# Modulation in four column groups, and eight tiles normalised while its weights load

## The chip, the cores and the metric

The kernel runs on one Trainium2 chip, on all 8 cores, each with its own share of the batch and with no exchange between them. Each core has five engines with programs of their own: TensorE (PE, matmuls; PEld is its weight load), VectorE (DVE), ScalarE (ACT), GpSimd (POOL) and SyncE (SP, which here only starts transfers). They share SBUF; TensorE writes PSUM, which has eight banks of 128 partitions by 512 float32. The metric is the device time of the slowest core in microseconds (us).

## What is computed

One layer of an adaptive-norm block on `x` of shape (16, 2048, 1024), float32, with 16 condition vectors `c`; a core has two of the 16 sequences.

```
mod = (silu(c) @ wmod)  ->  sa, ca, ga, sb, cb, gb          (each 16 x 1024)
ga = sign(ga) * max(|ga|, 0.25);   gb likewise
h = layernorm(x) * (1 + ca) + sa
x = x + ga * causal_mean(h)               # mean over all earlier tokens and itself
h = layernorm(x) * (1 + cb) + sb
x = x + gb * sum over the 2 best of 8 experts of  weight_e * (h @ W_e.T + b_e)
```

The router's logits are `h @ gate_w.T`, softmaxed; each token goes to its two best experts with their probabilities as weights.

## The kernel before, in words

**Tiles.** A core's 4096 tokens are 32 tiles of 128 rows, 64 rows from each of its two sequences (`NT` = 32). The expert products run over tiles of 128 gathered token slots of one expert, 71 in all (`NB`): 25 pairs in a steady part and 21 at the end.

**Modulation.** `lhsC` holds silu(c), each of the two conditions repeated over 64 columns, so that each result comes out already spread over the 128 partitions. `wmod` (1024 x 6144) comes in 16 transfers of 128 x 3072 through a ring of three slots in `wsl`, the tensor which later holds the expert weights; ScalarE's queue starts 11 of them, SP's 5. For each, TensorE makes six full-width matmuls into six banks (L204). A float32 matmul is two records in the trace. After the first eight transfers VectorE makes `abc` = ga (1 + ca) and `bbc` = ga sa; after the last eight `sbb` = sb, `cb1` = 1 + cb and `gbH` = gb. Only then does the loop over tiles begin.

**A tile.** In the order of its chain: VectorE's statistics of `x` (`stats1`, L390 to L393), ScalarE's root and VectorE's reciprocal (`root`), `spread` (L417 to L419: two triangular matrices scaled by 1/sigma and `xm` = (x - mean) abc), TensorE's `before` (L213: two matmuls with the lower triangle onto running sums in two banks that are never cleared), VectorE's `evict` (L480: sums times 1/(t+1) plus `xb`, where GpSimd's `base`, L757, made `xb` = x + bbc), TensorE's `after` (L222: the rest of the tile's rows onto the running sums, so that each bank then holds the whole sum), SP's `xstore` of the new x, `stats2`, `root`, ScalarE's `norm` (L676), VectorE's `scale` (L468) and GpSimd's `shift` (L763), which give the second `h`; SP's `hstore` of it to `h1s`.

**Routing a tile.** TensorE's `flip` (L235, eight transposes), ScalarE's `copies` (L660), TensorE's `logits` (L245), VectorE's `pick` (L426 to L438, the two best), ScalarE's `expo`, TensorE's `rank` (L253), VectorE's `place` (L446 to L462, positions in the experts' lists), GpSimd's `enlist` (L770, two indirect transfers into the list in DRAM).

**Products.** VectorE's `choose` takes the expert with the most waiting tokens; GpSimd's `slots` (L788) reads list entries, `weights_a` and `weights_b` load an expert's weights, `gather` (L805) fetches 128 rows; TensorE's `turn` (L264) transposes them, ScalarE's `hcopies` brings them to `hT`, `first_half` and `second_half` make the products (L271), VectorE's `finish` (L573, L579) adds the bias and multiplies with the gate, GpSimd's `put` (L846) adds rows to the output.

**Order.** Each engine's program is an order written out by hand; a step `s` treats tile s and its neighbours. The first eight tiles (`LEAD`) and two more steps (`LAG`) run before the first product; from s = 10 on each step holds one tile of routing and two of products, and after tile 32 there are products alone. The waits are on counting semaphores (`Gate` leaves out those that are already met), and transfers of one queue start in the order in which its engine issues them.

## Time and profile before

| | |
|---|---|
| Runs | 1555.12 us median of 3 (1550.53 to 1562.25) |
| Profiled execution, slowest core (core 2) | span 1528.8 us; the cores lie between 1513.5 and 1528.8 |
| What lies around the span | 26.3 us between the profiled span and the median of the runs; the profiled execution has no time of its own beside its span |
| Busy share of the span | PE 90%, VectorE 47%, ScalarE 21%, GpSimd 40% |
| Chain that ended last | PE 42%, DMA 38%, issue 9%, VectorE 5%, GpSimd 4% |
| First expert product | 302.3 us after the span's start |
| DMA | 311 MB, mean 203 GB/s |

The profile is one execution on the chip, read on its slowest core. Busy time counts an engine's instructions; a wait is put down to what released it. The chain that ended last is followed back from the last instruction, at each step to what released it. PEclk is the clock that TensorE was granted: 1.00 is 2.4 GHz, 0.50 would be 1.2 GHz all the time, and a mean between is a mixture of the two. Microseconds count from the span's start.

### The profile page before, as it was taken

To read this page: it belongs to the slowest core of one execution; us is meant where nothing else is said; L and a number is where in the kernel's file an instruction comes from. 1 tells how busy PE (TensorE), PEld (TensorE's weight loads), DVE (VectorE), ACT (ScalarE), POOL (GpSimd) and SP (SyncE) were. 2 spreads that over 40 slices of the span, in tenths; PEclk is the share of its full clock that TensorE was granted. 3 is DMA by queue.
4 is the path that set the end of the run, shared out by engine and by line. 5 is a ranking of instruction groups with operands and counts; after the bars stand their busy time and mean duration, and the time that the engine had idled before them with its cause. 6 is when DMAs were issued, how large, how long until landed. Compare 5 with 4: busy or idle time off the path is not lost.

```text
span 1528.8 us, 14477 instructions; the slowest of 8 cores (1513.5 to 1528.8 us)
## 1 busy us (share of the span) xinstructions
PE 1381.8 (90%) x4120; PEld 686.0 (45%) x4120; DVE 713.6 (47%) x1740; ACT 326.8 (21%) x475; POOL 610.9 (40%) x437
## 2 busy tenths in 40 slices
PE   5794677599999999999999999999999999999996
PEld 2341434245544455544555554555454444444442
DVE  0106777646656555655666556555324322222231
ACT  0001333222222223322222222222221111111110
POOL 0002454444444444444455544544334334343431
PEclk9997767599999999999999999999999999999998
DMA  7873333677888878988888888888778949696344
GB/s 232 262 250 107 112 108 111 191 221 211 217 232 211 231 223 221 237 220 231 233 248 240 230 232 227 233 234 218 215 182 245 266 105 301 171 280 173 68 99 110
DMA packets 55294, 311.09 MB, mean 203 GB/s; under 512 B 14112, under 2 KB 14240, under 8 KB 44448
## 3 DMA queue, kind: packets, MB, share of 16 engines
q0 software_dynamic: 38016, 231.53, 56.7%
q1 hardware_dynamic: 15472, 60.82, 12.6%
q10 hardware_dynamic: 1728, 17.83, 3.7%
q8 instruction: 34, 0.56, 0.2%
q14 instruction: 44, 0.36, 0.1%
HBM read 297.94 MB, written 72.00 MB: 242 GB/s over the span
## 4 chain that ended last, share of the span: by engine, by line
PE 42%; DMA 38%; issue 9%; DVE 5%; POOL 4%; ACT 1%; POOLq 0%; ACTq 0%; DVEq 0%
PE ps L271 29%; DMA slots<-vals,posI 14%; DMA out<-yb,lt 10%; DMA hG<-h1s,lt 7%; PE ps L204 4%; DMA lt<-slots,rowsI 4%; DMA wsl<-wmod 3%; PE ps L213 3%; PE ps L264 2%; DVE xm L419 2%; POOL out L846 2%; PE ps L245 2%; POOL slots L770 1%; PE ps L235 1%; PE ps L222 1%
## 5 line engine op out<-in xcount | busy, mean ns | idle before, releaser
L271 PE MATMUL ps<-wsl,hT 128*128 128x512 f32 x2272 | 1000.1, 597 | 0.9 <-ACT hT L693 0.9
L271 PEld LDWEIGHTS ps<-wsl,hT 128*128 128x128 f32 x2272 | 427.4, 191 | 504.5 <-issue 504.5
L573 DVE TENSOR_TENSOR yb<-ps,wsl 128x512 f32<-128x512 f32 x142 | 98.2, 692 | 446.9 <-PE ps L271 445.5
L846 POOL DMA_INDIRECT out<-yb,lt x71 | 131.7, 1855 | 292.4 <-DVE yb L579 174.9
L788 POOL DMA_INDIRECT lt<-slots,rowsI x71 | 75.5, 1063 | 311.3 <-DMA slots<-vals,posI 283.5
L693 ACT COPY hT<-ps 128x512 f32<-128x512 f32 x142 | 76.6, 588 | 464.4 <-PE ps L264 464.4
L757 POOL TENSOR_TENSOR xb<-xt,bbc 128x1024 f32<-128x1024 f32 x32 | 84.2, 2633 | 134.7 <-DMA xt<-x 115.1
L204 PE MATMUL ps<-wsl,lhsC 128*128 128x512 f32 x192 | 91.3, 637 | 31.3 <-DMA vals<-vals 14.7
L213 PE MATMUL ps<-xm,triR 128*128 128x512 f32 x128 | 76.1, 726 | 47.4 <-DVE xm L419 47.4
L264 PE MATMUL ps<-cst,hG 128*128 128x128 f32 x568 | 76.7, 279 | 38.9 <-DMA hG<-h1s,lt 37.1
L579 DVE TENSOR_TENSOR yb<-yb,Gt 128x1024 f32<-128x1024 f32 x71 | 107.8, 1519 | 7.4
L805 POOL DMA_INDIRECT hG<-h1s,lt x71 | 77.0, 1084 | 49.7 <-DMA lt<-slots,rowsI 25.7
L660 ACT COPY lhsC<-ps 128x512 f32<-128x512 f32 x64 | 34.6, 586 | 288.3 <-PE ps L235 288.2
L561 DVE SCALAR_TENSOR_TENSOR Gt<-gb,lt,t 128x1024 f32<-128x1024 f32 x71 | 91.1, 1283 | 10.9 <-ACT t L684 8.6
L264 PEld LDWEIGHTS ps<-cst,hG 128*128 128x128 f32 x568 | 65.6, 144 | 65.3 <-issue 65.2
L763 POOL TENSOR_TENSOR h<-h,sbb 128x1024 f32<-128x1024 f32 x32 | 76.0, 2374 | 36.7 <-DVE h L468 36.1
L770 POOL DMA_INDIRECT slots<-vals,posI x64 | 65.6, 1024 | 55.4 <-DVE vals L462 38.9
L684 ACT ACTIVATE t<-gb,lt 128x1024 f32<-128x1024 f32 x71 | 82.0, 1156 | 8.5 <-DVE Gt L561 8.5
L667 ACT ACT_TABLE_LOAD x31 | 39.8, 1283 | 184.1 <-DVE nmx L429 184.1
L222 PE MATMUL ps<-xm,loR 128*128 128x512 f32 x128 | 75.6, 722 | 2.0 <-DVE x L480 2.0
L245 PEld LDWEIGHTS ps<-gateT_s,lhsC 128*128 128x128 f32 x512 | 65.5, 202 | 25.5 <-issue 25.5
L204 PEld LDWEIGHTS ps<-wsl,lhsC 128*128 128x128 f32 x192 | 38.7, 205 | 83.0 <-issue 83.0
(97 smaller groups left out, 913.2 us busy)
## 6 DMA issues: line engine op xcount, KB each, us to landing
wsl<-wmod ACTq DMA_DIRECT2D x11, 1536.0 KB, 8.3
xt<-x SPq DMA_DIRECT2D x32, 512.0 KB, 5.6
out<-x SPq DMA_DIRECT2D x32, 512.0 KB, 3.6
h1s<-h SPq DMA_DIRECT2D x32, 512.0 KB, 13.7
wsl<-wmod SPq DMA_DIRECT2D x5, 1536.0 KB, 9.8
lt<-slots,rowsI POOLq DMA_INDIRECT x71, 3.9
hG<-h1s,lt POOLq DMA_INDIRECT x71, 11.7
out<-yb,lt POOLq DMA_INDIRECT x71, 10.9
```

What stands on the lines that cost most here:

```text
L204: ins = mm(ps[j6][:, :], lhsC[:, k * 128:(k + 1) * 128], wsl[:, r * 3072 + j6 * 512: r * 3072 + (j6 + 1) * 512], start=(k == 0), stop=(k = ...
L213: mm(acc[h][:, :], triR[:, s * 128:(s + 1) * 128], xm[:, s * D + h * 512: s * D + (h + 1) * 512], start=(i == 0), stop=True, skip_group_ch ...
L222: ins = mm(acc[h][:, :], loR[:, s * 128:(s + 1) * 128], xm[:, s * D + h * 512: s * D + (h + 1) * 512], start=False, stop=True, skip_group_ ...
L245: ins = mm(pL, hTs[:, k * 128:(k + 1) * 128], gateT[:, k * E:(k + 1) * E], start=(k == 0), stop=(k == KC - 1))
L264: ins = tr(pT[k // 4][:, (k % 4) * 128:(k % 4 + 1) * 128], hG[:, s * D + k * 128: s * D + (k + 1) * 128], idn)
L271: return mm(bank(j, og)[:, :], hT[:, s * D + k * 128: s * D + (k + 1) * 128], wsl[:, w * WS + k * D + og * 512: w * WS + k * D + og * 512 ...
L561: stt(Gt[:, s * D:(s + 1) * D], gb1[:], ltf[:, c:c + 1], t0[:], ALU.mult, ALU.add).then_inc(S["v_G"], 1)
L573: tt(yb[:, o:o + 512], bank(j, og)[:, :], wsl[:, w * WS + 8 * D + og * 512: w * WS + 8 * D + og * 512 + 512], ALU.add).then_inc(sem, 1)
L579: tt(y, y, Gt[:, s * D:(s + 1) * D], ALU.mult).then_inc(sem, 1)
L684: eng.activation(t0[:], gb0[:], AF.Copy, scale=ltf[:, (j % 8) * 4 + 1:(j % 8) * 4 + 2]).then_inc(S["a_t0"], 1)
L757: eng.tensor_tensor(xb[:, s * D:(s + 1) * D], xt[:, s4 * D:(s4 + 1) * D], bbc[:], ALU.add).then_inc(S["g_xb"], 1)
L846: eng.indirect_dma_start(out=out[:, :], out_offset=token(j), in_=yb[:, (j % 3) * D:(j % 3 + 1) * D], in_offset=None, compute_op=ALU.add).t ...
```

## The change

**Modulation.** `lhsC` holds each condition 16 times instead of 64, so a matmul has 32 columns. The weights are laid out anew in DRAM: 12 parts, each the half (512 columns) of one of the six outputs in the order ga, ca, sa, cb, sb, gb, and each 128 x 4096, so one transfer brings all that a half needs. `raw(n)` makes its eight matmuls into the four quarters of one bank, two on each, with four different pieces of the weights; ScalarE copies the bank (`raw_copy`), and `spread_mod(n)`, one matmul with a constant 0/1 matrix `sel2`, sums the four quarters and spreads the two conditions over 128 partitions in bank 7. VectorE and ScalarE turn each half into `abc`, `bbc`, `cb1`, `sbb`, `gbH`. All transfers of it are now on SP's queue, with the tiles' loads between them.

**Tiles.** `xm` becomes `center`: z = (x - mean)/sigma, one `tensor_scalar`, without `abc`; the triangular matmuls use the constant matrices. So sums no longer need the modulation. The second pass is ScalarE's `mean` (sums times 1/(t+1)), VectorE's `weigh` (times `abc`) and `join` (plus `xb`), in place of `evict`.

**Order.** While the weights load, the first eight tiles get their statistics, `center`, `before`, `mean` and `after`, one tile between two parts. When `bbc` is there (`v_b` at 4), GpSimd makes all eight `base`, and VectorE makes `weigh`, `join` and `stats2` of the eight, with ScalarE's root and `norm`. Then a loop of eight steps routes them (`scale`, `shift`, `flip`, `logits`, `pick`, `rank`, `place`, `enlist`); the two halves of gb are made in its second to fourth step. Tiles 8 to 10 follow beside the first gathers, and from s = 10 on the steps are as before except for `center`, `mean`, `weigh` and `join`. For the eight tiles, x and the second `h` lie in `home`, a tensor over the later buffers of the products, and the new x in the unused end of `wsl` and in `hG`. SP's stores of tiles 0 to 4 stand between the transfers of parts 9, 10 and 11.

The diff, cut to its core (the buffers' helpers `X`, `XB`, `X1`, `H1` and `Z` only name places; `half(t, h)` is a column half):

```diff
-    chh = nc.dram_tensor("c", [128, KC * 128], F32, kind="ExternalInput").ap()
+    chh = nc.dram_tensor("c", [128, KC * 32], F32, kind="ExternalInput").ap()
...
-    wmh = nc.dram_tensor("wmod", [D, 6 * D], F32, kind="ExternalInput").ap()
+    wmh = nc.dram_tensor("wmod", [MODS * 128, RING], F32, kind="ExternalInput").ap()
...
-        def mod():
+        def raw(n):
+            r, g = n % 3, n % 2
             pe.wait_ge(S["a_silu"], 1)
...
+            pe.wait_ge(S["d_wm%d" % r], 16 * (n // 3 + 1))
+            if n >= 2:
+                pe.wait_ge(S["a_raw"], n - 1)
+            for k in range(KC):
+                q = 32 * (k % 4)
+                ins = mm(ps[5 + g][q:q + 32, :], lhsC[:, k * 32:(k + 1) * 32],
+                         wsl[:, r * RING + k * HALF:r * RING + (k + 1) * HALF],
+                         start=(k < 4), stop=(k >= 4))
+            ins.then_inc(S["p_raw"], 1)
+        def spread_mod(n):
+            pe.wait_ge(S["a_raw"], n + 1)
+            if n in (1, 2):
+                pe.wait_ge(S["v_ga"], 3 * n - 2)
+                pe.wait_ge(S["a_ab"], n)
+            elif n in (3, 4, 5, 6):
+                pe.wait_ge(S["v_b"], n - 2)
+            elif n in (7, 8, 9, 10):
+                pe.wait_ge(S["a_b"], n - 6)
+            elif n == 11:
+                pe.wait_ge(S["v_ga"], 7)
+                pe.wait_ge(S["a_ab"], 3)
+            mm(ps[7][:, :], sel2, half(rawS, n % 2), start=True,
+               stop=True).then_inc(S["p_bc"], 1)
         def before(i):
-            s = i % 2
-            pe.wait_ge(S["v_xm"], 3 * (i + 1))
+            pe.wait_ge(S["v_z"], i + 1)
             for h in range(2):
...
+                mm(acc[h][:, :], tri, half(Z(i), h), start=(i == 0), stop=True,
                    skip_group_check=True).then_inc(S["p_tri"], 1)
         def after(i):
-            s = i % 2
             for h in range(2):
...
+                pe.wait_ge(S["a_P"], 2 * i + 1 + h)
+                ins = mm(acc[h][:, :], lo, half(Z(i), h),
                          start=False, stop=True, skip_group_check=True)
             ins.then_inc(S["p_lo"], 1)
         def flip(i, turned):
-            s = i % 3
             pe.wait_ge(S["g_h1"], i + 1)
             if i:
...
+        pe.wait_ge(S["d_const"], 16)
+        before(0)
+        for n in range(7):
+            raw(n)
+            after(n)
+            spread_mod(n)
+            before(n + 1)
+        raw(7)
+        after(7)
+        spread_mod(7)
+        raw(8)
+        spread_mod(8)
+        raw(9)
+        spread_mod(9)
+        for s in range(1, LEAD + 1):
+            flip(s - 1, 0)
+            if s >= 2:
+                rank(s - 2)
+            if s == LEAD:
+                before(LEAD)
+            logits(s - 1)
+            if 2 <= s <= 3:
+                raw(8 + s)
+                spread_mod(8 + s)
+        after(LEAD)
+        rank(LEAD - 1)
+        before(LEAD + 1)
+        after(LEAD + 1)
+        flip(LEAD, 0)
+        before(LEAD + 2)
+        logits(LEAD)
+        after(LEAD + 2)
+        rank(LEAD)
+        turn(0, LEAD + 1)
+        for s in range(LAG, LAG + NU):
             u = s - LAG
             b = 2 * u
...
+        def sa_half(n):
+            h = n % 2
+            ve.wait_ge(S["p_bc"], n + 1)
+            tt(half(bbc, h), ps[7][:, :], half(gbH, h), ALU.mult).then_inc(S["v_b"], 1)
...
+        def center(i):
+            s = i % 2
+            if i >= 2:
+                ve.wait_ge(S["p_lo"], i - 1)
+            ve.wait_ge(S["v_rs1"], i + 1)
+            ts(Z(i), X(i), mv1[:, 2 * s:2 * s + 1], rs1[:, s:s + 1],
+               ALU.subtract, ALU.mult).then_inc(S["v_z"], 1)
+        def weigh(i):
+            ve.wait_ge(S["v_b"], 4)
+            ve.wait_ge(S["a_P"], 2 * (i + 1))
+            tt(X1(i), X1(i), abc[:], ALU.mult).then_inc(S["v_m"], 1)
+        def join(i):
+            ve.wait_ge(S["g_xb"], i + 1)
+            ve.wait_ge(S["v_m"], i + 1)
+            tt(X1(i), X1(i), XB(i), ALU.add).then_inc(S["v_x1"], 1)
...
+            ve.wait_ge(S["a_b"], 4)
+            tt(H1(i), H1(i), cb1[:], ALU.mult).then_inc(S["v_mul"], 1)
...
-        mod()
-        for s in range(-2, LAG + NU):
+        init()
+        stats1(0)
+        stats1(1)
+        inv1(0)
+        center(0)
...
+        inv1(5)
+        center(5)
+        sa_half(4)
+        stats1(7)
+        inv1(6)
+        center(6)
+        sa_half(5)
+        inv1(7)
+        center(7)
+        weigh(0)
+        for i in range(LEAD):
+            join(i)
+            stats2(i)
+            if i + 1 < LEAD:
+                weigh(i + 1)
+            inv2(i)
+        scale(0)
+        scale(1)
+        for s in range(1, LEAD + 1):
+            if s + 1 < LEAD:
+                scale(s + 1)
+            if s >= 2:
+                place(s - 2)
+            if s == 5:
+                stats1(LEAD)
+            if s == 6:
+                inv1(LEAD)
+                center(LEAD)
+                stats1(LEAD + 1)
+            if s == 7:
+                inv1(LEAD + 1)
+            pick(s - 1)
+            if 3 <= s <= 4:
+                gb_half(7 + s)
+        place(LEAD - 1)
+        choose(0)
+        weigh(LEAD)
+        center(LEAD + 1)
...
+        inv1(LEAD + 2)
+        inv2(LEAD)
...
+            gates(b)
+            if s < NT - 1:
+                center(s + 1)
             if s + 2 < NT:
...
-            if 2 <= s <= LEAD:
-                place(s - 2)
+            if s < NT - 1:
+                weigh(s + 1)
+                join(s + 1)
+            if s + 2 < NT:
+                inv1(s + 2)
             if s < NT:
...
+        def raw_copy(n):
+            ac.wait_ge(S["p_raw"], n + 1)
+            if n >= 2:
+                ac.wait_ge(S["p_bc"], n - 1)
+            eng.copy(half(rawS, n % 2), ps[5 + n % 2][:, :]).then_inc(S["a_raw"], 1)
...
+        def mean(i):
+            if i >= LEAD + 2:
+                ac.wait_ge(S["d_xs%d" % (i % 2)], 16 * (i // 2))
+                ac.wait_ge(S["a_z"], i - 1)
+            for h in range(2):
+                ac.wait_ge(S["p_tri"], 2 * i + 1 + h)
+                eng.activation(half(X1(i), h), acc[h][:, :], AF.Copy,
+                               scale=cst[:, C_RECT + i:C_RECT + i + 1]).then_inc(S["a_P"], 1)
...
+        ac.wait_ge(S["d_const"], 16)
+        root1(0)
+        root1(1)
+        for n in range(8):
+            mean(n)
+            raw_copy(n)
+            if n < 2:
+                magnitude(n)
+            if n + 2 < LEAD:
+                root1(n + 2)
+            if n >= 6:
+                shape(n)
+        root2(0)
+        norm(0)
+        root2(1)
+        norm(1)
...
+        mean(LEAD)
+        expo(LEAD - 1)
+        mean(LEAD + 1)
+        root1(LEAD + 2)
+        root2(LEAD)
+        norm(LEAD)
+        copies(LEAD)
+        mean(LEAD + 2)
+        root1(LEAD + 3)
+        root2(LEAD + 1)
+        norm(LEAD + 1)
+        expo(LEAD)
+        hcopies(0)
+        gate0(0)
+        for s in range(LAG, LAG + NU):
...
-                gate0(b + 2)
+            if s <= NT:
+                copies(s - 1)
+            if s + 1 < NT:
+                mean(s + 1)
+            if s + 2 < NT:
+                root1(s + 2)
+            if s < NT:
...
         def base(i):
...
+            po.wait_ge(S["v_b"], 4)
+            po.wait_ge(S["d_x%d" % (i % 8)], 16 * (i // 8 + 1))
+            if i < LEAD:
+                po.wait_ge(S["v_z"], i + 1)
+            elif i >= LEAD + 2:
+                po.wait_ge(S["v_x1"], i - 1)
...
+            if s + 1 < LEAD:
+                shift(s + 1)
+            if s >= 2:
+                enlist(s - 2)
+            if s >= 7:
+                base(s + 1)
+        enlist(LEAD - 1)
+        slots(0)
+        slots(1)
+        weights_a(0)
+        gather(0)
+        weights_b(0)
+        gather(1)
+        base(LEAD + 2)
+        shift(LEAD)
+        base(LEAD + 3)
+        shift(LEAD + 1)
+        enlist(LEAD)
+        slots(2)
+        slots(3)
+        weights_a(1)
+        for s in range(LAG, LAG + NU):
             u = s - LAG
             b = 2 * u
-            if u >= -1:
-                gather(b + 2)
+            gather(b + 2)
             if s + 2 < NT:
                 base(s + 2)
             if u >= 1:
                 put(b - 1)
-            if u >= -1:
...
         sp = Gate(eng)
         def xload(i):
...
+            if i >= LEAD + 4:
+                sp.wait_ge(S["v_z"], i - 3)
                 sp.wait_ge(S["g_xb"], i - 3)
-            eng.dma_start(out=xt[:, s * D:(s + 1) * D],
-                          in_=xh[i * 128:(i + 1) * 128, :]).then_inc(S["d_x%d" % s], 16)
+            eng.dma_start(out=X(i), in_=xh[i * 128:(i + 1) * 128, :]
+                          ).then_inc(S["d_x%d" % (i % 8)], 16)
+        def wm_load(n):
+            r = n % 3
+            if n >= 3:
+                sp.wait_ge(S["p_raw"], n - 2)
+            eng.dma_start(out=wsl[:, r * RING:(r + 1) * RING],
+                          in_=wmh[n * 128:(n + 1) * 128, :]).then_inc(S["d_wm%d" % r], 16)
         def xstore(i):
             s = i % 2
-            sp.wait_ge(S["v_ev"], 2 * (i + 1))
+            sp.wait_ge(S["v_x1"], i + 1)
...
-                          in_=h1[:, s * D:(s + 1) * D]).then_inc(S["d_hs%d" % s], 16)
...
         eng.dma_start(out=cst[:], in_=csh[:]).then_inc(S["d_const"], 16)
-        eng.dma_start(out=gateT[:], in_=gth[:]).then_inc(S["d_const"], 16)
-        eng.dma_start(out=vals[:], in_=vih[:]).then_inc(S["d_const"], 16)
+        xload(1)
+        wm_load(0)
+        xload(2)
+        wm_load(1)
+        xload(3)
+        wm_load(2)
+        xload(4)
+        wm_load(3)
+        xload(5)
+        wm_load(4)
+        xload(6)
+        wm_load(5)
+        xload(7)
+        wm_load(6)
+        wm_load(7)
+        eng.dma_start(out=gateT[:], in_=gth[:]).then_inc(S["d_gt"], 16)
+        eng.dma_start(out=vals[:], in_=vih[:]).then_inc(S["d_vals"], 16)
+        wm_load(8)
         eng.dma_start(out=lst[:, :].rearrange("(p n) w -> p (n w)", p=128),
                       in_=lih[:]).then_inc(S["d_li"], 16)
...
+        xstore(0)
+        wm_load(9)
+        xstore(1)
+        xstore(2)
+        wm_load(10)
+        xstore(3)
+        xstore(4)
+        wm_load(11)
+        xstore(5)
+        xstore(6)
+        xstore(7)
...
+        hstore(2)
+        hstore(3)
+        sp.wait_ge(S["v_ga"], 12)
+        sp.wait_ge(S["d_pad"], 16)
         for p0 in (0, 64):
             eng.dma_start(out=gb0[p0:p0 + 64, :], in_=gbH[0:64, :]).then_inc(S["d_gb"], 16)
...
-    wm = np.ascontiguousarray(wmod)
+    parts = wmod.reshape(KC, 128, 6, 2, HALF)[:, :, [2, 1, 0, 4, 3, 5]]
```

## Rows read from the trace of the kernel before

**Rows 1.** Stretches: start:end, length, busy of each engine (instructions), PEclk, DMA share, GB/s.

```profile
25.00:50.00 25.00, 24.70 (x54) 10.93 (x55) 0.00 (x0) 0.00 (x0) 0.00 (x0) 0.93 0.74 241
50.00:75.00 25.00, 14.23 (x32) 5.85 (x32) 6.06 (x11) 1.08 (x2) 0.00 (x0) 0.92 0.78 266
...
200.00:225.00 25.00, 18.99 (x66) 11.12 (x65) 18.58 (x65) 11.04 (x16) 10.69 (x8) 0.70 0.37 107
...
600.00:650.00 50.00, 49.91 (x160) 25.22 (x159) 33.13 (x71) 15.42 (x22) 17.64 (x14) 1.00 0.86 220
```

**Rows 2.** Chain that ended last, up to the first product: start, length, what.

```profile
1.98 23.18 DMA wsl<-wmod
...
195.39 3.29 DVE xm L419
198.81 3.75 PE ps L213 x4
...
210.39 3.29 DVE xm L419
...
264.93 3.00 PE ps L245 x16
...
302.34 9.17 PE ps L271 x16
```

**Rows 3.** The page: SP's queue (packets, MB, share of 16 engines); the products.

```profile
q1 hardware_dynamic: 15472, 60.82, 12.6%
...
L271 PE MATMUL ps<-wsl,hT 128*128 128x512 f32 x2272 | 1000.1, 597 | 0.9 <-ACT hT L693 0.9
```

**Rows 4.** Groups of 0 to 330 us: line, engine, form, count | busy, mean ns | idle before.

```profile
L204 PE MATMUL ps<-wsl,lhsC 128*128 128x512 f32 x192 | 91.3, 637 | 31.3 <-DMA vals<-vals 14.7 <-DMA wsl<-wmod 8.9 <-DVE onesB L378 7.7
L213 PE MATMUL ps<-xm,triR 128*128 128x512 f32 x48 | 38.4, 947 | 47.4 <-DVE xm L419 47.4
...
L245 PE MATMUL ps<-gateT_s,lhsC 128*128 128x8 f32 x160 | 23.3, 281 | 12.3 <-ACT lhsC L660 12.3
...
L235 PE MATMUL ps<-cst,h 128*128 128x128 f32 x80 | 14.6, 345 | 0.0
...
L468 DVE TENSOR_TENSOR h<-h,cb 128x1024 f32<-128x1024 f32 x11 | 13.5, 1226 | 3.3 <-ACT h L676 3.0 <-issue 0.3
...
L660 ACT COPY lhsC<-ps 128x512 f32<-128x512 f32 x20 | 10.9, 581 | 10.5 <-PE ps L235 10.4
...
L390 DVE BATCH_NORM_STATS2 st<-x 128x6 f32<-128x512 f32 x11 | 7.4, 670 | 0.2 <-issue 0.2
```

**Rows 5.** Order in time near 151 us: start, length, instruction [idle before it].

```profile
151.22 2.44 POOL L763 TENSOR_TENSOR h<-h,sbb 128x1024 f32<-128x1024 f32 x1 [9.30 <-DVE h L468]
151.38 3.36 DVE L419 SCALAR_TENSOR_TENSOR xm<-xt,mvs,abc 128x1024 f32<-128x1024 f32 x1
153.62 3.33 POOL L757 TENSOR_TENSOR xb<-xt,bbc 128x1024 f32<-128x1024 f32 x1
...
154.91 0.70 DVE L390 BATCH_NORM_STATS2 st<-xt 128x6 f32<-128x512 f32 x1 [0.17 <-DVE xm L419]
```

**Rows 6.** Order in time from the eighth tile's pick to the third turn.

```profile
269.13 0.17 DVE L438 TENSOR_TENSOR sel<-oh 128x8 bf16<-128x8 f32 x1
...
271.33 0.21 PE L253 MATMUL ps<-sel,sutB 128*128 128x8 bf16 x1
...
273.34 0.23 DVE L462 TENSOR_SCALAR vals<-cst,w 128x2 f32<-128x2 f32 x1
...
290.12 1.00 POOL L805 DMA_INDIRECT hG<-h1s,lt  x1 [0.38 <-issue]
...
296.22 0.98 POOL L770 DMA_INDIRECT slots<-vals,posI  x1 [0.31 <-issue]
...
312.88 0.99 POOL L788 DMA_INDIRECT lt<-slots,rowsI  x1 [15.68 <-DMA slots<-vals,posI]
...
335.02 1.06 PE L264 MATMUL ps<-cst,hG 128*128 128x128 f32 x8 [2.76 <-DMA hG<-h1s,lt]
```

545 lines of the change are left out of this document (282 added, 263 removed).

## The prediction, made before the changed kernel was run

> **What bounds the kernel now.** I read the page first: TensorE is busy 90% of the span, so what it leaves must lie in one place. The second view is the table by stretches [rows 1]. At 25 to 50 us DMA moves 241 GB/s, at 50 to 75 us 266: the modulation weights come in, and nothing else of the kernel runs. At 200 to 225 us TensorE has 19.0 of 25 us at a granted clock of 0.70, VectorE 18.6, DMA only 107 GB/s: no engine and no queue is full, so this is a chain. From 600 us TensorE has 49.9 of 50 us: the expert products are the bound, and a stage before them costs its full length.
>
> The chain of waits [rows 2] splits the front. Weights land from 2.0 us. Behind them tiles follow each other; two begin their `xm` at 195.39 and 210.39, so a tile costs 15.0 us. Its largest pieces are `xm` (3.3 us) and the first two triangular matmuls (3.8 us). The first expert product begins at 302.3 us. The group table [rows 4] gives prices of single operations, the order in time [rows 5] a lock between VectorE and GpSimd, and [rows 6] the passage from the eighth tile to the products.
>
> **The steady part is left alone.** Each step still issues the same products, turns, flips and four triangular matmuls. VectorE loses two 128-column scalings, one `xm` and two PSUM evictions and gains `center`, `weigh`, `join` and one small operation. At 1.23 us for a 1024-column operation [rows 4] the gained ones are 3.9 us, even before what is lost goes off, on an engine that has 33 of 50 us to do [rows 1]. ScalarE takes `mean`, two copies of 0.58 us [rows 4], on 15 of 50 us. The wait it adds: VectorE's `weigh` waits for `mean`, and `scale` and `finish` stand behind it, some 2 us later than now; the four matmuls of the second column half (3.5 us: two records each at the products' 1000.1/2272 = 0.44 us [rows 3]) stand before `finish`'s later half is wanted. I take 0; without that cover, 25 steps of up to 2 us cost 50 us. So the gain is how much sooner the products start.
>
> **Stage A, weights with eight tiles beside them.** The 25.2 MB of weights stay, now 12 parts of 2.1 MB; each tile adds 0.52 MB and the constants 0.5 MB. `bbc` needs parts 0 to 5 and, by VectorE's order, tile 7: 12.6 + 4.2 + 0.5 = 17.3 MB. At 250 GB/s, between the two rows, from 2.0 us: 71 us. TensorE per part: a full-width matmul here took 91.3/96 = 0.95 us (two records each) [rows 4]. Eight that do not overlap cost 7.6 us, eight in four groups at once a quarter, 1.9. No row shows four groups, so both ends stay in the range; I take 1.9, since the four write disjoint columns and partitions and read different weights. To this come a spread (0.95), and two `before` and two `after` matmuls at the price of the present lead (38.4 us for 12 tiles, 3.2 us per pair) [rows 4]: 9.3 us, under the 10.5 us that DMA needs for a part and a tile. Then `after`, spread and `sa_half` follow part 5: 7 us. `bbc` is ready at 78 us.
>
> The Trainium skill, TensorEngine Tiling (Array Packing), section Key Properties, says that a change of tiling mode drains TensorE, which speaks against two changes in every part. No row here shows such a change. At one matmul record each (0.64 us) as an estimate, it would add 1.3 us a part, still hidden by DMA in stage A, and some 3 us to stage C.
>
> **Stage B, finishing eight tiles.** VectorE per tile: `weigh` 1.23, `join` 1.23, two statistics of 0.67 and their sum (0.23 as the small operation of [rows 6]) 1.57, `inv2` 0.5 as two small operations: 4.6 us with hops, eight are 37. GpSimd starts all eight `base` at the same moment. The order in time [rows 5] shows what that does: `xm`, which reads two arrays of SBUF, began at 151.38 just behind a GpSimd addition, took 3.36 us and ended 1.1 us after it; the next addition (3.33) waited in its turn; the statistics beside that one took 0.70 as ever. Eight `base` of 2.4 us (as the addition at 151.22) alternate with about five VectorE operations, each held up to 2.4 us: 12 us more. The low end is 0, if `tensor_tensor` passes where `scalar_tensor_tensor` is held; I take 12, as the row is nearest in its operands. With 3 us for hops, `scale(0)` starts at 78 + 37 + 12 + 3 = 130 us. The Trainium skill, SBUF — State Buffer, section SBUF: two separate sides, makes two SBUF inputs the condition and not the operation's name: by that the 12 stand, and by the name alone the time would be 1478.
>
> ScalarE's first `root2` is queued behind `shape(7)`, so behind part 7 (16.8 + 4.2 + 0.5 MB, 88 us) and its matmuls: 95 us, where VectorE would want `inv2(0)` at about 90. GpSimd goes on with its `base` meanwhile, so this wait and the lock overlap: 0 beside the 12.
>
> By bytes all of this is fed: parts 8 to 11 end near 97 to 135 us. SP queues `wmod` parts 9, 10 and 11 behind the stores of tiles 0, 2 and 4, so behind `join` at about 85, 105 and 115 us. Each is earlier than the transfer before it ends, so 0. Past that point part 9 and then `scale(0)` would move by every us that `join(0)` is late.
>
> **Stage C, routing eight tiles.** First `scale` 1.2, `shift` 2.4 (held 1.2), flips 1.5 (14.6/10), copies and hops 1.0, logits 2.3 (23.3/10) [rows 4]: logits(0) end at 139.6 us. The loop then is: pick 1.4 us (from the logits' end at 267.93 [rows 2] to 269.30 [rows 6]), `scale` 1.2, then `place`, which took 2.0 us from the end of the rank matmul to 273.57 [rows 6]. Its first three operations read PSUM; I put 0.8 us of it behind the `shift` (2.4) that starts with it: 3.2. With hops 6.1 us instead of 15.0; seven are 43. At the second and third step `raw`, copy and `spread` stand between logits and the next flip: 5 us each, 10 together (21 if the groups do not overlap). The `gb` halves and the statistics of tiles 8 and 9 add 3 after overlap, `before(8)` 3.2: logits(7) end at 199, `after(8)` and rank(7) at 202 us. Before, that rank ended at 271.6 [rows 6].
>
> **The passage.** Now, from rank(7) to the turn of the third product tile takes 335.0 − 271.6 = 63.4 us [rows 6]. After it, GpSimd reaches `shift(8)` only behind gather(1), which was issued 18.6 us after rank, and behind `base(10)`: shift(8) ends at +24. Flip, `before(10)`, logits, `after(10)`, rank follow: the first turn at +36, the product at +38 instead of 30.8. From there the third turn needs 30 us of TensorE work (302.3 to 335.0 without an idle 2.8): +68. The second list entry of tile 8 is written later too, but the slots were read 15.7 us after it [rows 6], mostly behind weights already in flight, so GpSimd arrives near +65. I take +4.5; bounds 0 and +10.
>
> **Sum.** 202 + 68 = 270 against 335.0: −65 us. The profiled span of 1528.8 becomes 1464. The median 1555.1 lies 26.3 above that span, which I keep: **1490 us**.
>
> **Rivals.** *Groups in turn.* If the groups do not overlap, TensorE needs 15.0 us a part against 10.5 at the lead's prices, or 11.4 at the products' (13 matmuls of two records of 0.44). The clock is near 1 where TensorE has no pauses [rows 1], so the second: from part 0 at 17 us, six parts to 85, `bbc` +8; the two late parts +11: 1509. For it: no row shows an overlap. Against: nothing orders them.
>
> *Light routing.* If no lock costs in stage B (−12) and the busier TensorE keeps a clock near 1 in stage C (some 8 us of its 43 and of the triangles): 1470.
>
> *Slower: one queue does not carry the load.* Weights came over two queues, now over SP's alone. `scale(0)` waits for part 9; to its end go 26.9 MB. At half the rate, 125 GB/s, that is 217 us, `scale(0)` 226, third turn 366: 1586. It decides below 146 GB/s; from 135 it is over 1% slower. Against it: SP's queue moved 60.8 MB with 12.6% of the 16 engines' span, 60.8/(0.126 x 1528.8) = 316 GB/s while it had them [rows 3].
>
> *It does not do what it says:* if `join` cannot run beside the load, because stage B waits for part 9 after all, it costs the 37 us again: 1527.
>
> **Chances.** Forecast 0.62 (own range 1477 to 1504), light 0.14, groups in turn 0.14, stage B after the load 0.04, slower 0.04, in between 0.02. The range adds up the bounds: below, no lock (12), the clock (8), no delay in the passage (4.5), 266 GB/s (4): 1461; above, groups in turn (19), a passage of 10 (5.5), 241 GB/s (3): 1518. That leaves out stage B after the load, the slower case and the far tails of the two neighbours. Faster or slower counts from 1%, 15.6 us, what a measurement of this kernel can tell: faster 0.94, same 0.02, slower 0.04.
>
> **What would show it.** Modulation records ending near 140 us, the first `weigh` at 78 us and the last `join` near 127, then logits every 6 us, the first product at 240. Four `raw` matmuls that start within one record's length show the groups; gaps of a record each show the rival. `weigh` rows over 2 us beside `base` show the lock. A first `weigh` past 100 us, or steady steps of more than 36 us, would make the prediction wrong.

## The result, and the profile after

The changed kernel takes **1489.06 us** (median of 4 executions, 1484.25 to 1491.29); before, in the same comparison, 1552.82 (4 executions). The ratio is 0.9622, with a 95% interval of 0.9566 to 0.9678, so 3.8% faster. The forecast was 1490 in a range of 1461 to 1518. The total came out to a microsecond, but two of its terms missed by 15 us each in opposite directions, and that is what the rest is about. The same changed kernel gave 0.9765 [0.9676, 0.9853] (e2) and 0.9797 [0.9713, 0.9881] (e11) in two later comparisons, on other chips: a gain of 31 to 36 us instead of the 65 forecast. Some executions, of either kernel, ran at a clearly lower clock on a whole die and are left out of every ratio.

The profiled execution took 1490.79 us, 2.3 more than the span of its slowest core (core 5, 1488.5 us). The stretches of that core, with the columns of [rows 1]:

```profile
25.00:50.00 25.00, 21.33 (x95) 7.54 (x88) 10.18 (x20) 7.44 (x14) 0.00 (x0) 1.00 1.01 344
50.00:75.00 25.00, 22.08 (x84) 7.46 (x82) 18.67 (x20) 7.97 (x14) 13.50 (x5) 1.00 0.97 334
75.00:100.00 25.00, 9.66 (x36) 2.18 (x36) 22.16 (x34) 9.78 (x15) 11.38 (x4) 0.67 0.97 310
100.00:125.00 25.00, 7.33 (x34) 6.80 (x34) 16.48 (x30) 8.44 (x12) 10.12 (x4) 0.50 0.69 247
150.00:175.00 25.00, 17.10 (x89) 15.97 (x89) 18.50 (x75) 8.84 (x17) 13.13 (x11) 0.53 0.79 163
...
600.00:650.00 50.00, 49.36 (x142) 24.17 (x141) 29.64 (x70) 11.58 (x18) 21.43 (x15) 0.95 0.81 246
```

Three things differ from [rows 1]. While the weights load, DMA now moves 334 to 344 GB/s with the 16 engines fully busy, and TensorE pauses. TensorE, busy 9.66 of 25 us from 75 us on, has its clock at 0.50 from 100 us, the lower of its two levels (1.2 of 2.4 GHz). And at 600 us its clock is 0.95 where it was 1.00.

Order in time on TensorE, two parts of the modulation (start, length, instruction, records in one row):

```profile
24.82 1.92 PE L248 MATMUL ps<-wsl,lhsC 128*32 128x512 f32 x16 [1.01 <-DMA wsl<-wmod]
26.68 1.98 PE L277 MATMUL ps<-xm,cst 128*128 128x512 f32 x4
28.50 1.02 PE L265 MATMUL ps<-h,cst 128*128 128x512 f32 x2
29.36 1.88 PE L271 MATMUL ps<-xm,cst 128*128 128x512 f32 x4
31.92 1.92 PE L248 MATMUL ps<-wsl,lhsC 128*32 128x512 f32 x16 [0.69 <-DMA wsl<-wmod]
```

Eight matmuls of a part (L248, 16 records) take 1.92 us: the four groups overlap. Ahead of each part shown stands a wait for its weights, so the load sets the pace.

Rows of the page that answer to [rows 3] (SP's queue; the products):

```profile
q1 hardware_dynamic: 16480, 78.19, 15.9%
...
L325 PE MATMUL ps<-wsl,home 128*128 128x512 f32 x2272 | 1041.0, 617 | 1.0 <-ACT home L877 1.0
```

The same 2272 records take 1041.0 us instead of 1000.1.

**Where the time went**, on the slowest core of each profile (third turn: the start of L318's third group, L264 before):

| stage | forecast | measured |
|---|---|---|
| `bbc` ready | 78 | 61.2 |
| from there to `scale(0)` | 52 | 48.8 |
| `scale(0)` to the last rank | 72 | 78.1 |
| the last rank to the third turn | 68 | 66.8 |
| third turn | 270 (335.0 before) | 254.9 |
| third turn to the end | 1193.8 as before, plus an offset of 26.3 | 1233.6, plus 2.3 |

The front gained 80 us instead of 65 (76 by the medians over all cores in the next table); the rest lost 40 against the profiled execution of before, where 26.3 had been kept in reserve.

### The profile page after: what moved, and what is told of

It is laid out like the page before. It is cut to its first block, busy times and chain, and to the rows that moved or that the text cites. A ratio compares the mean times of both kernels' runs of the same rounds, so it can differ in the third digit from the quotient of the medians.

```text
span 1488.5 us, 14829 instructions; the slowest of 8 cores (1457.9 to 1488.5 us)
## 1 busy us (share of the span) xinstructions
PE 1370.4 (92%) x4144; PEld 679.1 (46%) x4144; DVE 705.8 (47%) x1698; ACT 375.6 (25%) x575; POOL 618.9 (42%) x437
## 4 chain that ended last, share of the span: by engine, by line
PE 60%; DMA 26%; issue 6%; POOL 4%; DVE 3%; ACT 1%; POOLq 0%; DVEq 0%; SPq 0%; ACTq 0%
PE ps L325 47%; DMA slots<-vals,posI 8%; DMA out<-home,lt 8%; DMA home<-h1s,lt 4%; DMA lt<-slots,rowsI 3%; PE ps L299 3%; PE ps L318 3%; DMA wsl<-wmod 3%; PE ps L271 2%; PE ps L277 2%; PE ps L288 1%; PE ps L248 1%; POOL out L1066 1%; POOL xb L973 1%; POOL slots L984 1%
## 5 line engine op out<-in xcount | busy, mean ns | idle before, releaser
L325 PE MATMUL ps<-wsl,home 128*128 128x512 f32 x2272 | 1041.0, 617 | 1.0 <-ACT home L877 1.0
L325 PEld LDWEIGHTS ps<-wsl,home 128*128 128x128 f32 x2272 | 440.4, 197 | 528.0 <-issue 528.0
L1066 POOL DMA_INDIRECT out<-home,lt x71 | 137.9, 1942 | 371.1 <-DVE home L664 199.9
L658 DVE TENSOR_TENSOR home<-ps,wsl 128x512 f32<-128x512 f32 x142 | 97.0, 689 | 400.5 <-PE ps L325 375.2
L877 ACT COPY home<-ps 128x512 f32<-128x512 f32 x142 | 76.2, 584 | 465.9 <-PE ps L318 465.9
L664 DVE TENSOR_TENSOR home<-home 128x1024 f32<-128x1024 f32 x71 | 99.2, 1397 | 7.7 <-DVE home L658 0.5
L646 DVE SCALAR_TENSOR_TENSOR home<-gb,lt,home 128x1024 f32<-128x1024 f32 x71 | 94.1, 1326 | 3.7 <-ACT home L868 1.4
L318 PE MATMUL ps<-cst,home 128*128 128x128 f32 x568 | 77.3, 281 | 15.9 <-DMA home<-h1s,lt 14.1
L271 PE MATMUL ps<-xm,cst 128*128 128x512 f32 x128 | 68.9, 666 | 19.1 <-DVE xm L483 19.1
L318 PEld LDWEIGHTS ps<-cst,home 128*128 128x128 f32 x568 | 66.8, 145 | 42.0 <-issue 42.0
L299 PEld LDWEIGHTS ps<-gateT_s,hTs 128*128 128x128 f32 x512 | 74.0, 225 | 26.1 <-issue 26.1
L868 ACT ACTIVATE home<-gb,lt 128x1024 f32<-128x1024 f32 x71 | 81.9, 1153 | 8.2 <-DVE home L646 8.2
L299 PE MATMUL ps<-gateT_s,hTs 128*128 128x8 f32 x512 | 71.7, 276 | 12.5 <-DVE cE L549 7.4
L277 PE MATMUL ps<-xm,cst 128*128 128x512 f32 x128 | 68.5, 662 | 0.0
```

The source lines that it names most:

```text
L271: mm(acc[h][:, :], tri, half(Z(i), h), start=(i == 0), stop=True, skip_group_check=True).then_inc(S["p_tri"], 1)
L277: ins = mm(acc[h][:, :], lo, half(Z(i), h), start=False, stop=True, skip_group_check=True)
L299: ins = mm(pL, hTs[:, k * 128:(k + 1) * 128], gateT[:, k * E:(k + 1) * E], start=(k == 0), stop=(k == KC - 1))
L318: ins = tr(pT[k // 4][:, (k % 4) * 128:(k % 4 + 1) * 128], hG[:, s * D + k * 128: s * D + (k + 1) * 128], idn)
L325: return mm(bank(j, og)[:, :], hT[:, s * D + k * 128: s * D + (k + 1) * 128], wsl[:, w * WS + k * D + og * 512: w * WS + k * D + og * 512 ...
L646: stt(Gt[:, s * D:(s + 1) * D], gb1[:], ltf[:, c:c + 1], t0[:], ALU.mult, ALU.add).then_inc(S["v_G"], 1)
```

## The experiments

The twelve runs used three chips: e1 to e4 one, e5 to e8 another, e9 to e12 a third. This table gives the stages of the core whose trace was read, then the third turn over all eight cores, and the mean length of a product record by core from the third turn on. The last rank is the start of its matmul here; the stages above go to its end.

| run | `bbc` | `scale(0)` | last rank | third turn: median, range | product record, ns |
|---|---|---|---|---|---|
| before | | | 271.3 | 327.6, 323.3 to 335.0 | 594 to 596 |
| after | 61.2 | 110.0 | 187.9 | 251.8, 248.3 to 254.9 | 608 to 618 |
| e1 | | | | 326.8, 323.9 to 342.9 | 593 to 609 |
| e2 | 61.5 | 110.3 | 185.5 | 251.1, 248.8 to 256.1 | 593 to 608 |
| e3 | 87.3 | 142.9 | 230.2 | 295.2, 291.7 to 298.8 | 593 to 596 |
| e4 | 62.2 | 142.6 | 220.0 | 282.0, 279.3 to 284.5 | 593 to 596 |
| e5 | 62.1 | 110.8 | 187.3 | 250.5, 246.6 to 255.6 | 594 to 596 |
| e6 | 61.7 | 112.4 | 182.0 | 244.8, 239.4 to 248.5 | 594 to 595 |
| e7 | 62.2 | 107.8 | 185.7 | 248.6, 244.4 to 255.4 | 593 to 596 |
| e8 | 62.1 | 110.8 | 188.7 | 250.0, 245.1 to 253.7 | 593 to 609 |
| e9 | 61.9 | 107.0 | 184.9 | 249.6, 243.8 to 253.6 | 606 to 621 |
| e10 | 63.6 | 114.2 | 183.7 | 247.5, 242.8 to 251.6 | 608 to 622 |
| e11 | 62.4 | 111.2 | 186.5 | 251.6, 247.6 to 256.0 | 596 to 609 |
| e12 | 62.5 | 118.8 | 185.9 | 249.6, 243.4 to 254.9 | 593 to 622 |

The third turn of the changed kernel scatters by some 8 us over the cores (12 and 19 in the two runs of before); its median repeats within 1 us (after, e2, e11).

### e1 and e2: whose is the slower steady part?

Both kernels again, unchanged, on one chip.

> The kernel before, unchanged, so that its steady part is seen in the same session as the others. In the first profiles the products' records took 1000.1 us before and 1041.0 after for the same 2272 records, at granted clocks of 0.949 (core 2) and 0.913 (core 5). Theory A, the lower clock belongs to the session or the execution and not to the change: here the profiled cores show 0.92 to 0.94 over the whole run, products near 1030 to 1045 us, a profiled span of 1545 to 1560, ratio 1.00. Theory B, the change lowers the clock in the steady part: here 0.945 to 0.952 again, products at 1000 to 1005 us and a span near 1530, with 20 us of the timed runs outside the span.

> The changed kernel, unchanged, beside e1 on one chip. Both theories: ratio 0.956 to 0.968. Theory A: its cores show the clock of e1 in the steady part (stretch 400 to 1000 us) within 0.01, and what is gained is what the start of the products gains, 80 us less what the longer front saw at a lower clock. Theory B: steady clock 0.03 to 0.05 below e1's and products 30 to 45 us longer than in e1, so that half of the front's gain is given back.

Products from the third turn on, groups by line: before again on core 7; after again on core 2; and, for comparison, core 5 of the first profile of after:

```profile
L271 PE MATMUL ps<-wsl,hT 128*128 128x512 f32 x2224 | 1003.5, 609 | 0.0
```

```profile
L325 PE MATMUL ps<-wsl,home 128*128 128x512 f32 x2224 | 971.8, 593 | 0.0
```

```profile
L325 PE MATMUL ps<-wsl,home 128*128 128x512 f32 x2224 | 1019.4, 617 | 0.0
```

Both kernels show both lengths, so neither expectation held whole; the ratio of e2, 0.9765, also lies above the 0.956 to 0.968 of both. Where the records are long, the clock fell: core 7 of before again, in stretches of 100 us:

```profile
400.00:500.00 100.00, 100.00 (x321) 50.84 (x320) 63.98 (x153) 27.38 (x40) 45.53 (x33) 1.00 0.89 238
500.00:600.00 100.00, 96.72 (x270) 47.81 (x269) 48.21 (x137) 21.64 (x31) 40.60 (x30) 0.88 0.80 222
600.00:700.00 100.00, 100.00 (x262) 48.94 (x262) 47.38 (x122) 23.32 (x35) 44.56 (x32) 0.79 0.69 199
700.00:800.00 100.00, 100.00 (x309) 50.24 (x308) 48.19 (x148) 25.23 (x36) 41.37 (x29) 0.96 0.75 221
```

TensorE is as busy in the third row as in the first and does 262 records instead of 321. Core 6 shows the same dip at the same time (0.89, then 0.80), cores 2 to 5 none; in after again cores 0 and 1 have it from 600 to 750 us (0.79). In the first two profiles, the 40 us by which the part from the third turn on is longer (1233.6 against 1193.8) are the 42.6 us by which its products took longer (1019.4 against 976.8).

At a like clock the part has grown as well. On one chip, the four cores of e1 with records of 593 to 594 ns needed 1162 to 1180 us for it, the six cores of e2 with 593 to 596 ns 1184 to 1197: 18 us more in the mean. Of these, 14 are TensorE's waits ahead of its turns for gathered rows: 9 us in the mean of those cores of e1 (1.3 on core 3), 23 in e2. The spans of the timed executions say the same: cores with a mean clock of 0.95 or more have a median span of 1495 us before and 1442 in e2, and 1502 before and 1450 in e11 on its chip. That is 53 us less, where the third turn comes 76 us sooner, so some 20 us of the front's gain are given back. In the profile of before, on yet another chip, the part took 1186 to 1195 us with 19 to 27 us of these waits, as in e2, so they are not the change's alone. What sets them was not tried.

Whether the low clock is likelier with the changed kernel stays open. In the profiles it is in all cores of after, e9 and e10, in six of eight in e11 and e12, in four of e1, in two of e2 and e8, and in none of before and e3 to e7. The timed executions lean towards the change on two chips. Take as lowered a core whose mean clock over its run is below 0.935 with the kernel before and below 0.945 with the changed one (in the profiles of e1 and e2 the undisturbed cores lie at 0.936 to 0.953 and at 0.950 to 0.959): that is 24 of 136 cores of before (e1 among them) against 16 of 40 of e2 on one chip, and 20 of 88 against 58 of 64 of e11 on another.

### e3: the same products in one column group

```diff
-                q = 32 * (k % 4)
-                ins = mm(ps[5 + g][q:q + 32, :], lhsC[:, k * 32:(k + 1) * 32],
+                ins = mm(ps[5 + g][0:32, :], lhsC[:, k * 32:(k + 1) * 32],
...
-                         start=(k < 4), stop=(k >= 4))
+                         start=(k == 0), stop=(k == KC - 1))
```

> The changed kernel with all eight modulation matmuls of a part on the same 32 columns, so that none can overlap; nothing else moves. Theory 1, the overlap of the groups matters little because weights set the pace, and 241 to 266 GB/s before was TensorE's pace and not the queues' limit: here raw takes 6.9 us at a clock of 1.0 (1.92 in the changed kernel), a part needs 11.6 us of TensorE, so DMA falls from 340 to about 230 GB/s, bbc comes at 61 + 6 x 3.5 = 82 us, the two late parts cost up to 10 us more in stage C: 25 to 32 us slower than e2. Theory 2, DMA is quick because of one queue or longer rows: DMA keeps above 300 GB/s in bursts, and the loss comes from TensorE alone, still near the rival of the prediction: 19 us slower.

The spread and ScalarE's copy are cut to the 32 partitions that are left. Ratio to before 0.9898 [0.9831, 0.9965]. Core 4, stretches, then one part on TensorE:

```profile
25.00:50.00 25.00, 25.00 (x56) 7.03 (x55) 7.98 (x16) 5.66 (x11) 0.00 (x0) 1.00 0.96 312
50.00:75.00 25.00, 25.00 (x55) 7.04 (x55) 6.16 (x13) 4.29 (x8) 0.00 (x0) 1.00 0.57 209
```

```profile
40.91 7.05 PE L247 MATMUL ps<-wsl,lhsC 128*32 128x512 f32 x16
```

The eight matmuls now take 7.05 us instead of 1.92, and a part 11.4 to 11.9 us, where the prediction had worked out 11.4 for this rival; `bbc` follows at 87.3 (86 by that rival). From 50 us DMA falls to 209 GB/s at a share of 0.57, and TensorE never pauses. That is the look of [rows 1]: 241 GB/s, a share of 0.74, TensorE busy 24.70 of 25 us. Whether the longer rows of a transfer (4096 numbers instead of 3072) or the single queue help besides was not tried. The third turn comes 44 us later than in e2, more than either expectation (25 to 32, or 19): 26 us of `bbc`, 7 more until `scale(0)` and 12 in the routing, where two steps have a `raw` in them. By time the two ratios differ by 0.0133, some 20 us: e2 has cores at the low clock, and at a mean clock of 0.95 or more the spans differ by 45 us (1486 against 1442). So the column groups carry 44 of the 76 us by which the products start sooner.

### e4: second pass only after the load

`weigh` and GpSimd's `base` wait for the last half of `sbb`, ScalarE copies parts 8 and 9 ahead of the roots, and the first store stands behind part 9.

```diff
+            ve.wait_ge(S["a_b"], 4)
...
+            po.wait_ge(S["a_b"], 4)
...
-        xstore(0)
         wm_load(9)
+        xstore(0)
```

> The changed kernel with weigh and base held until part 9 is spread (a_b at 4) instead of part 5; ScalarE makes the copies of parts 8 and 9 before the roots, and SP sends part 9 ahead of the first store. This undoes the overlap of the second pass with the load. Theory, the front is one chain whose pieces add: part 9 then comes at about 80 us, the second pass starts near 84 instead of 61.4, and all later stages move by 19 to 24 us: 1508 to 1513. Rival, the second pass is hidden behind parts 10 and 11 anyway, which routing needs in its second and third steps: within 6 us of e2.

`scale(0)` 142.6 instead of 110.3, third turn 31 us later than in e2. The second pass itself keeps its length: 47.5 us from its first `weigh` at 95.1, against 45.7 from 64.3 in after. So running it beside the load hides some 31 us, close to the 37 of the rival in the prediction. It is more than the 19 to 24 expected, as part 9 landed at 88.5 us and not at 80. Its four executions took 1482.1 to 1712.2 us, and there is no ratio for them.

### e7 and e9: the lock, and the root behind it

The lock is the one that the prediction read off [rows 5]: a VectorE operation on two arrays of SBUF and a GpSimd addition hold each other up. Here `base` of the first eight tiles is one column wide, so these kernels leave the addition out of the other columns.

```diff
+            w = 1 if i < LEAD else D
-            eng.tensor_tensor(XB(i), X(i), bbc[:], ALU.add)
+            eng.tensor_tensor(XB(i)[:, 0:w], X(i)[:, 0:w], bbc[:, 0:w], ALU.add)
```

> GpSimd's base of tiles 0 to 7 made one column wide (this leaves gate times shift out of the other columns of these tiles). Theory 1, the lock costs little because VectorE waits for the first root2 behind shape(7) anyway: weigh(0), join(0) and center(7) fall from 3.0 to 3.4 to about 1.23 us, but scale(0) comes only 2 to 4 us sooner (106 to 108 instead of 110). Theory 2, the lock costs the 12 us of the prediction: scale(0) at 98.

e9 also moves `root2(0)` and `norm(0)` of ScalarE ahead of `shape(7)`.

> The one-column base of the earlier run (gate times shift is left out of the other columns of tiles 0 to 7), and besides the first root2 and norm of ScalarE ahead of shape(7). With the base whole the root ahead gained nothing, with the base cut alone the second pass gained 2 us of 48 and VectorE stood 7.8 us before the first inv2. Theory 1, lock and late root hide each other, each worth about 10 us by itself: without both, eight tiles of 4.46 us follow the first weigh at 63, scale(0) at 99 to 100. Theory 2, something else (part 7, the second root) is late next: scale(0) stays above 105.

VectorE in order of time: the changed kernel (core 5), then e7 (core 5).

```profile
61.40 2.99 DVE L483 TENSOR_SCALAR xm<-home,mv,rs 128x1024 f32<-128x1024 f32 x1
64.31 3.39 DVE L489 TENSOR_TENSOR wsl<-wsl,abc 128x1024 f32<-128x1024 f32 x1
67.81 3.19 DVE L494 TENSOR_TENSOR wsl<-wsl,home 128x1024 f32<-128x1024 f32 x1
...
75.60 0.17 DVE L514 RECIPROCAL rs<-sq 128x1 f32<-128x1 f32 x1 [1.30 <-ACT sq L824]
...
87.81 1.23 DVE L494 TENSOR_TENSOR wsl<-wsl,home 128x1024 f32<-128x1024 f32 x1
```

```profile
62.34 0.83 DVE L483 TENSOR_SCALAR xm<-home,mv,rs 128x1024 f32<-128x1024 f32 x1
63.09 1.21 DVE L489 TENSOR_TENSOR wsl<-wsl,abc 128x1024 f32<-128x1024 f32 x1
64.40 1.23 DVE L494 TENSOR_TENSOR wsl<-wsl,home 128x1024 f32<-128x1024 f32 x1
...
76.23 0.16 DVE L514 RECIPROCAL rs<-sq 128x1 f32<-128x1 f32 x1 [7.78 <-ACT sq L824]
```

With next to nothing of GpSimd's additions beside them, `center`, `weigh` and `join` fall by 2.0 to 2.2 us each: the lock is real. Over the first three tiles the excess is 2.2 + 2.2 + 2.0 for these three, then 0.5, 0.3, 0.4, 1.7 and 0.4 for the five operations behind them: about 10 us. But VectorE then stands 7.78 us at `inv2(0)`, and `scale(0)` comes only 2.2 us sooner (some 3 by the medians over the cores, 111.1 and 107.9). In e9, ScalarE and VectorE in order of time (core 3):

```profile
72.95 0.59 ACT L795 COPY h<-ps 128x512 f32<-128x512 f32 x1 [1.24 <-PE ps L248]
73.43 0.30 ACT L824 ACTIVATE sq<-mv,cst 128x1 f32<-128x1 f32 x1
73.83 0.16 DVE L514 RECIPROCAL rs<-sq 128x1 f32<-128x1 f32 x1 [5.69 <-ACT sq L824]
...
106.98 1.22 DVE L566 TENSOR_TENSOR home<-home,cb 128x1024 f32<-128x1024 f32 x1
```

The root, moved ahead of `shape(7)`, still stands behind the copy of part 7. That part landed at 70.8 us, and its matmuls ran from 70.9, when TensorE was also through with what stood ahead of them. So the expectation of 99 fell (107.0, and 108.2 by the median): under the lock lies ScalarE's order, and under that the load and TensorE's order. The Trainium skill, SBUF — State Buffer, section SBUF: two separate sides, describes an exclusive lock, taken for a whole instruction, against VectorE instructions with two SBUF inputs or in a two-port mode; the rows agree (`weigh` 3.39, and `center`, which reads one array, 2.99).

### e5, e6, e8, e10 to e12: the eight routing steps

e5: idle matmuls, whose result nobody reads, keep TensorE going behind each of the last five joins, each rank and each `logits`; one of the three places is shown. e6: the `raw` matmuls of parts 10 and 11 ahead of the first flip, the transfers of parts 9 to 11 one store earlier, and the two halves of gb a step or two sooner.

```diff
                 rank(s - 2)
+                warm(5, 128)
```

```diff
         raw(9)
         spread_mod(9)
+        raw(10)
+        raw(11)
+        spread_mod(10)
```

> The changed kernel with idle matmuls on TensorE (cst by cst into a free bank, read by nobody): 4 to 6 of 512 columns behind each of the last five joins, five of 128 behind each rank and two behind each logits of the eight routing steps. In the changed kernel the granted clock from 100 to 200 us is 0.50 to 0.67, the logits of a step take up to 3.55 us, and scale(0) to rank(7) takes 75 to 78 us. Theory 1, the low clock sets the step's length: clock over 0.9 there, logits 1.9 us, flip 1.1 us, scale(0) to rank(7) 62 us, third turn 13 us sooner (237 instead of 249 to 256). Theory 2, VectorE's and ScalarE's hops set it: the clock rises, the stage shortens by less than 4 us.

> The changed kernel with modulation parts 9 to 11 queued one store earlier, and the raw matmuls of parts 10 and 11 and the spread of part 10 ahead of the first flip, where TensorE is idle; the second spread stays in step 2, one gb half each in steps 1 and 3. Theory 1, these matmuls lengthen the second and third routing step (13.3 and 9.8 us from logits to logits, against 7 to 8 of the others): the two steps at about 8, rank(7) and the third turn 7 to 8 us sooner. Theory 2, the gb halves on VectorE and the table load of ScalarE lengthen them: less than 3 us.

e5: the clock rises (0.91 instead of 0.50 at 100 to 125 us, 0.66 instead of 0.53 at 150 to 175) and the stage does not shorten: 76.5 us from `scale(0)` to the last rank, third turn at 250.5. e6: 69.6 us instead of 75 to 78, third turn 244.8, some 6 us under after, e2 and e11: the two late parts do lie on the path, as expected. Ratios to before, on one chip: 0.9609 [0.9532, 0.9686] and 0.9571 [0.9492, 0.9649]; the changed kernel itself did not run on that chip.

e8 puts four edits together: these two, the earlier root, and the sum for the next logits (L549) ahead of the reciprocal in `place`.

> The changed kernel with four edits together: the idle matmuls of the first run, the early parts of the second, the first root2 and norm ahead of shape(7), and in place the sum that the next logits wait for ahead of the reciprocal that waits for ScalarE. If each stands on the path as the trace has it: 13 + 8 + 4 (the stall before 75.6 us) + 5 (0.7 us in each of seven steps): third turn 25 to 30 us sooner than the changed kernel's 249 to 256, at about 224, and the time shorter by as much. If the steps overlap (a warm TensorE already hides the raw matmuls): 15 us.

Third turn 250.0, ratio 0.9717 [0.9607, 0.9827]: not 25 sooner, not even e6's 6. The idle matmuls are to blame for part of it: TensorE was busy 22.1 of 25 us at 100 to 125, and the first logits began at 129.0 instead of 117.5.

e10 keeps e6 and the earlier sum, e12 adds shorter idle matmuls to it, e11 is the changed kernel beside them.

```diff
-            ve.wait_ge(S["a_ex"], i + 1)
-            eng.reciprocal(rr[:], ssum[:, s:s + 1]).then_inc(S["v_gt"], 1)
             ve.wait_ge(sem, 6 * i + 1)
             tt(cE[:], cE[:], pC, ALU.add).then_inc(sem, 1)
+            ve.wait_ge(S["a_ex"], i + 1)
+            eng.reciprocal(rr[:], ssum[:, s:s + 1]).then_inc(S["v_gt"], 1)
```

> The early gb parts of the earlier run, and in place the sum that the next logits wait for (L549) ahead of the reciprocal that waits for ScalarE's exponential; no idle matmuls. Theory 1, that wait is in every step's chain (0.8 us between pend and the sum, 1.8 us more behind the table load): rank(7) at 176 to 178 instead of 182, third turn near 238 instead of 244, the time some 12 us under the changed kernel of the same call. Theory 2, something else ends the steps (flip and shift): rank(7) still at 181 to 182.

> The changed kernel, unchanged, on the chip of this call: third turn at 246 to 256 us; the time from it to the end is 1180 to 1200 us on cores whose product records average 593 to 598 ns, and longer by the products' own excess on cores with longer records.

> The kernel of the run before last with idle matmuls that stay short (bf16, 512 columns, at least 0.22 us each): 14 behind each of the last five joins, five behind each rank, two behind each logits. The first attempt raised the clock to 0.91 at 100 to 125 us but only to 0.66 at 150 to 175, and its own records stood in the chain. Theory 1, the low clock costs 3 us a step (8.2 us a step at half clock, 5.1 in the one step at full clock): clock over 0.9 from 100 to 175, rank(7) 12 us sooner than without them, near 165. Theory 2, the clock rises and rank(7) moves less than 4 us.

e10: 69.5 us of routing, as e6 without the edit (69.6), so the wait for the exponential is not what ends the steps. e12: 67.1 us, with the clock at 0.75 and 0.77 where e10 has 0.57 and 0.50. Two microseconds for that much clock, and they do not last: `scale(0)` came 4.6 us later than in e10 (118.8 against 114.2), and the last rank 2.2 later. Core 2 of e12 shows why a step gains so little:

```profile
161.31 2.34 POOL L998 TENSOR_TENSOR home<-home,sbb 128x1024 f32<-128x1024 f32 x1 [1.00 <-DVE home L579]
161.53 2.16 DVE L564 SCALAR_TENSOR_TENSOR prod<-cst,i,tmp 128x8 f32<-128x8 f32 x1
161.65 1.92 PE L299 MATMUL ps<-gateT_s,hTs 128*128 128x8 f32 x16 [0.22 <-DVE cE L560]
...
165.18 0.69 DVE L479 BATCH_NORM_STATS2 st<-xt 128x6 f32<-128x512 f32 x1
...
166.69 0.15 DVE L536 MAX8 v<-ps 128x8 f32<-128x8 f32 x1
```

The logits (L299) run at full speed and end at 163.6, but the `pick` that waits for them (MAX8) begins at 166.7, straight behind the statistics of a later tile. VectorE was held up by `place`: an operation on 8 columns took 2.16 us, beside GpSimd's `shift` (L998), which had started just before it and held the lock; the next such operation took 0.22 us. In the changed kernel the logits take 3.55 us there, and both chains end nearly together. So in this step the low clock has little price of its own: where VectorE also makes those statistics, as in one step more, there are two chains of like length, and the idle matmuls relieved one. For the other steps that is not shown. In the next step the clock was down again in e12 (logits 3.42 us). Relieving both, or holding the clock throughout, was not tried.

e11: the third turn comes where it was expected (251.6 in the median), but the two cores with records of 596 and 597 ns needed 1202 and 1207 us from there, more than the 1180 to 1200 expected.

By time e10, e11 and e12 can't be told apart: 0.9769 [0.9717, 0.9820], 0.9797 [0.9713, 0.9881] and 0.9783 [0.9729, 0.9836]. The gain of e6 is shown at the third turn, not in the time, and no version is shown to beat the changed kernel.

## Why the prediction was right, and where it was wrong

**The load: the term that was mis-sized.** 17.3 MB at 250 GB/s gave `bbc` at 78 us; measured 61.2. The 250 was read off [rows 1] as a limit of DMA. It was the pace of what used the weights: at 25 to 50 us TensorE was busy 24.70 of 25 us, and at 50 to 75 it stood 7.7 us until VectorE had read the six banks (the last wait in L204's line of [rows 4]). The share of the DMA engines was 0.74 to 0.78 in the same rows, and [rows 3] gave 316 GB/s for SP's queue while it had the engines, a number that the prediction used against a rival and not in its own sum. At 340 GB/s, between the two rows above, the same bytes take 51 us, and with the 2.0 and 7 of the prediction `bbc` comes at 60. e3 shows the confusion from the other side: with a slow TensorE the rate falls to 209.

**Groups.** 1.92 us for a part, as taken; the price of the rival's part (11.4 us) was near the 11.4 to 11.9 measured, and its `bbc` of 86 near 87.3. What it would cost in all, 19 us, was too low: e3 measures 44 at the third turn. Of the 25 between, 18 come from the forecast that it was set against, whose `bbc` stood on the slow load. The Trainium skill, TensorEngine Tiling (Array Packing), section Key Properties, has TensorE drain at a change of tiling mode; here 1.92 us from 24.82 end at 26.74, and the next matmul of full width is recorded from 26.68, so no cost of a change shows.

**Second pass.** 48.8 us against 52. The lock was priced at 12 and measures about 10, and the wait for the root overlaps it, as written; e7 and e9 add that taking the lock away is worth 2 to 3 us, since the root fills its place, and the root besides it nothing more. The root alone was not tried. The order of SP's queue was put at 0: parts 9 to 11 did start behind stores (71.5, 84.8 and 94.4 us), but `shape(9)` was done at 99.0, before VectorE's 110.0.

**Routing.** 78.1 against 72. Steps were put at 6.1 us; behind steps 2 and 3 they are 6.8 to 10.2 (logits at 148.82, 155.64, 162.61, 170.86 and 181.04, the last with `before(8)` ahead of it). What was not in the sum is the half clock (logits 3.55 us, flip 1.95, where 2.3 and 1.5 were taken from mixed rows) and the lock on `place`. The rival of a clock near 1 in this stage went the wrong way: 0.50 to 0.67. The 10 us for the two late `raw` were a little high: e6 got 6 to 8 back.

**Passage.** 66.8 against 68: right.

**Steady part: the term put at nothing.** The prediction took 0, and with its cover missing up to 50 us. Two things came instead. At a like clock on one chip the part is 18 us longer (e1 and e2), mostly in waits for gathered rows, which the prediction did not name; its own candidate, `weigh` behind `mean`, was not tested. And in the profiled execution of after, the low clock made the products 42.6 us longer. The prediction called steady steps of more than 36 us a sign against it. From one tile's logits to the next, in the mean of the last 20, it is 37.7 us on the profiled core, 36.1 to 36.9 on the six cores of e2 and 35.3 to 35.7 on the four of e1; the profile of before, at 36.3, was over that mark already.

The 26.3 us kept from the median were an offset without a cause; executions of before at such a lower clock would explain them, but those were not profiled. The profiled execution of after had 40 us more in this part. That the total fits is luck, two misses that cancel: 270 + 1193.8 + 26.3 = 1490.1, and 254.9 + 1233.6 + 2.3 = 1490.8. On the two chips of e2 and e11, where before ran faster, half of the forecast gain was measured.

## What to carry to other kernels

A transfer rate read from a stretch in which the consumer is busy all the time is the consumer's rate: look at the share of the DMA engines beside the GB/s before it goes into a sum. In a chain over several engines ask of every cost what stands ready to take its place; here the lock hid a late root, the root a load, and a slow TensorE a held-up VectorE; e7, e9 and e12 took one or two of them away and gained 2 to 3 us of their stage. Compare long steady parts on one chip, and by the length of one instruction's records, before crediting a change with their difference.

## What the runs showed of the hardware

The lower clock came in the steady part with TensorE as busy as before it, on pairs of cores at once (6 and 7 in e1, 0 and 1 in e2, 4 and 5 in e8, where these two had records of 609 ns and the others 593 to 596). It fell to 0.79 to 0.81 for some 200 us (e1, e2), or to 0.92 to 0.98 over most of the part (after; means of 100 us). And the lock does not ask for size: an operation on 8 columns took 2.16 us beside a GpSimd addition of 2.34, 0.22 without.
